# Inverse transforms stacked into 128 rows, sums with the input over 1024 columns, one PSUM tile for the convolution

**Trace summary.** How to read it: one execution, slowest core, us unless ns; L and a number is a source line. 1 busy time by engine, 2 the same in 40 slices (tenths; PEclk the granted TensorE clock), 3 DMA queues, 4 the chain that set the end, 5 groups by cost and what they waited for, 6 DMA issues and landing times. The chain is left out here.

```text
span 2292.1 us, 63040 instructions
## 1 busy us (share of the span) xinstructions
PE 1577.6 (69%) x25398; PEld 1192.3 (52%) x25398; DVE 1856.6 (81%) x3150; ACT 1379.5 (60%) x1315; POOL 554.8 (24%) x263
## 2 busy tenths in 40 slices
PE   0046565656656663345539999898998989989997
PEld 0045565555556663344536555555655555655553
DVE  7699999999999961114638898899998989889998
ACT  1477777777877850016815666566665656656665
POOL 0077777777878750000000000000000000000000
PEclk9987777777778785556669999999999999999999
DMA  7955555655556557872467999999898999989999
GB/s 313 364 205 202 197 195 194 207 193 195 196 190 210 195 209 217 292 243 59 102 120 164 254 261 257 248 254 268 247 262 239 264 249 267 245 241 261 253 269 262
DMA packets 411428, 519.28 MB, mean 227 GB/s; under 512 B 30992, under 2 KB 327184, under 8 KB 408080
## 3 DMA queue, kind: packets, MB, share of 16 engines
q1 hardware_dynamic: 266768, 371.88, 54.0%
q10 hardware_dynamic: 144384, 143.31, 22.6%
HBM read 346.27 MB, written 168.83 MB: 225 GB/s over the span
## 5 line engine op out<-in xcount | busy, mean ns | idle before, releaser
L1072 ACT ACTIVATE act_out<-c_ps,bn_shift,inv 128x1024 f32<-128x1024 f32 x256 | 307.9, 1204 | 357.1 <-PE c_ps L1148 250.7
L1122 PE MATMUL w_ps<-iw,zrow 65*128 65x256 f16 x3072 | 401.7, 283 | 100.8 <-DVE zrow L965 58.9
L422 POOL TENSOR_TENSOR g_lo<-x_or_w,g_hi 128x3584 f16<-128x3584 f32 x64 | 448.6, 7010 | 18.4 <-DVE g_hi L352 15.1
L1148 PE MATMUL c_ps<-whole,taps 128*32 128x512 bf16 x3120 | 411.7, 394 | 3.6 <-ACT act_out L1072 3.3
L1148 PE MATMUL c_ps<-split,taps 128*32 128x512 bf16 (+2 forms) x3168 | 411.7, 387 | 0.0
L1009 DVE SCALAR_TENSOR_TENSOR y<-w_ps,out_scale,y 128x512 f32<-128x512 f32 x512 | 360.1, 741 | 58.6 <-PE w_ps L1122 58.6
L1122 PEld LDWEIGHTS w_ps<-iw,zrow 65*128 65x128 f16 x3072 | 290.4, 101 | 219.5 <-DVE y L1009 97.2
L443 ACT ACTIVATE x_or_w<-x_or_w,shift,rstd 128x1024 f32<-128x1024 f32 x256 | 296.8, 1230 | 140.0 <-POOL shift L416 140.0
L1016 DVE SCALAR_TENSOR_TENSOR y<-act_out,cols,y 128x1024 f32<-128x1024 f32 x256 | 327.0, 1279 | 6.7 <-ACT act_out L1072 2.6
L323 DVE BATCH_NORM_STATS2 st<-x_or_w 128x6 f32<-128x512 f32 x512 | 309.5, 678 | 12.5 <-DMA x_or_w<-x 12.5
L521 PE MATMUL y_ps<-bh,g_hi 128*128 128x68 f16 x4096 | 246.6, 209 | 17.7 <-issue 14.1
(11 more groups left out here) (80 smaller groups left out, 1848.3 us busy)
## 6 DMA issues: line engine op xcount, KB each, us to landing
x_or_w<-x SPq DMA_DIRECT2D x64, 2048.0 KB, 9.3
y<-x SPq DMA_DIRECT2D x512, 256.0 KB, 5.8
out<-y ACTq DMA_DIRECT2D x512, 256.0 KB, 5.2
x_or_w<-w_pairs SPq DMA_DIRECT2D x64, 512.0 KB, 7.3
s<-spec SPq DMA_DIRECT2D x64, 260.0 KB, 4.4
wt<-w SPq DMA_DIRECT2D x8, 2048.0 KB, 22.8
w_pairs<-w_piece SPq DMA_DIRECT2D x16, 1024.0 KB, 4.1
spec<-so ACTq DMA_DIRECT2D x64, 138.1 KB, 4.0
```

The source lines that it names most:

```text
L422: nc.gpsimd.tensor_tensor(g_lo[:, k % 2, LO_DVE:UC, :], xin[:, k, LO_DVE:UC, :], g_hi[:, k % 2, LO_DVE:UC, :], ALU.subtract).then_inc(lo_p ...
L1072: nc.scalar.activation(act_out[:, q, :, :], c_ps[q][:, :, :], ACT.Relu, bias=shift[:, :], scale=inv[:, :]).then_inc(relu_done, 1)
L1122: ins = nc.tensor.matmul(w_ps[q % 2][:, c, :], zrow[:, i, s, h0:h0 + 4, :].rearrange("v h c -> v (h c)"), iw[0:V, l, :], start=n == 0, sto ...
L1148: ins = nc.tensor.matmul(c_ps[q][32 * r:32 * r + 32, to:to + m, :], taps[lanes, r, kx, :], tile[lanes, b:b + m, kx:kx + W], start=kx == 0, ...
```

**Timings so far.**

| what | value |
|---|---|
| median of three runs | 2304.33 us (2297.37 to 2310.89) |
| profiled execution, its span | 2293.89 us, 2292.1 us |
| VectorE (DVE) busy over the span | 1856.6 us (81%) |
| TensorE (PE) busy | 1577.6 us (69%) |
| ScalarE (ACT) busy | 1379.5 us (60%) |
| DMA moved | 519.28 MB, mean 227 GB/s |

**Computes.**

```python
# layer 1: group norm (16 groups, over pixels), then a spectral convolution:
#   Hartley transform, 64x64 middle frequencies mixed over channels, inverse transform, + bias
x = x + _L0_conv_ref(_gn(x), L0_conv_weight, L0_conv_bias)
# layer 2: group norm, sign of activations, 3x3 convolution with signs of weights,
#   batch norm with running moments, relu
x = x + _L1_conv_ref(_gn(x), L1_conv_weight, L1_conv_gamma, L1_conv_beta, L1_conv_running_mean, L1_conv_running_var)
```

**Patch.** The two parts of the spectrum are put side by side: `h_ps` and `zrow` grow from 65 to 128 lanes, so that two matmuls of `over_w` do what three did, and the four of `over_h` write the two halves of the output lanes in pairs. GpSimd now spreads the loaded spectrum into `zin`. The `w_ps` tiles take two banks each, and `add_x` has two instructions of 1024 columns in place of four of 512. `c_ps` is one tile in place of two, so a half chunk's convolution waits for relu of the half before it. In TensorE's step `over_h` moves ahead of the second half of the convolution. The store of the mixed spectrum is laid out for this.

```diff
-        h_ps = ps("h_ps", [V, OC, H])
-        w_ps = [ps(f"w_ps{i}", [128, 2, W]) for i in range(2)]
-        c_ps = [ps(f"c_ps{i}", [128, 4, W]) for i in range(2)]
+        h_ps = ps("h_ps", [128, OC, H])
+        w_ps = [ps(f"w_ps{i}", [128, 4, W]) for i in range(2)]
+        c_ps = ps("c_ps", [128, 4, W])
...
+                def spread(j, i, wait):
+
+                    pool.wait_ge(z_in[i], 64 * (j + 1))
+                    if wait:
+                        pool.wait_ge(dft_h, CHUNKS * (2 * j + i - 1))
+                    for part, to, of in ((slice(0, 2), 0, 0), (slice(0, 1), 32, 1), (slice(1, 2), 32, 0)):
+                        m = part.stop - part.start
+                        nc.gpsimd.tensor_tensor(zin[:, i, part, :, to:to + 32].rearrange("p s c m -> p (s c) m"),
+                                                z_raw[:, i, part, :, of:of + 32].rearrange("p s c m -> p (s c) m"),
+                                                nothing[:, :].unsqueeze(1).to_broadcast((128, m * C, 32)), ALU.add).then_inc(z_spread, 1)
...
-                        s = y[:, k, 2 * q:2 * q + 2, :]
-                        nc.vector.scalar_tensor_tensor(out=s, in0=w_ps[q % 2][:, :, :], scalar=out_scale[:, :], in1=s,
+                        s = y[:, k, 4 * q:4 * q + 4, :]
+                        nc.vector.scalar_tensor_tensor(out=s, in0=w_ps[q][:, :, :], scalar=out_scale[:, :], in1=s,
                                                        op0=ALU.mult, op1=ALU.add).then_inc(y_done, 1)
...
                     for c in range(OC):
-                        for n, (s, l) in enumerate(SPLIT):
-                            ins = nc.tensor.matmul(h_ps[:, c, :], zin[:, i, s, :, k * OC + c], ih[:, l, :],
-                                                   start=n == 0, stop=n == 2)
+                        for lanes_of in ((slice(0, 128), slice(0, 128)), (slice(0, 64), slice(64, 128))):
+                            for part, lanes in enumerate(lanes_of):
+                                first = lanes.stop - lanes.start == 128
+                                ins = nc.tensor.matmul(h_ps[64 * part:64 * part + 64, c, :], zin[lanes, i, part, k * OC + c, :],
+                                                       ih[lanes, part if first else 2, :], start=first, stop=not first)
...
-                        for c in range(2):
-                            h0 = 4 * (k * CB + 2 * q + c)
-                            for n, (s, l) in enumerate(SPLIT):
-                                ins = nc.tensor.matmul(w_ps[q % 2][:, c, :], zrow[:, i, s, h0:h0 + 4, :].rearrange("v h c -> v (h c)"), iw[0:V, l, :],
-                                                       start=n == 0, stop=n == 2)
+                        for c in range(4):
+                            h0 = 4 * (k * CB + 4 * q + c)
+                            rows_of = (128, 96)
+                            for l in range(2):
+                                ins = nc.tensor.matmul(w_ps[q][:, c, :], zrow[0:rows_of[l], i, l, h0:h0 + 4, :].rearrange("v h c -> v (h c)"), iw[0:rows_of[l], l, :],
+                                                       start=l == 0, stop=l == 1)
...
-                    if not first:
-                        pe.wait_ge(relu_done, QC * chunks_before(j, i, k) + q - 1)
+                    if q or not first:
+                        pe.wait_ge(relu_done, QC * chunks_before(j, i, k) + q)
...
                     if there(0):
-                        over_w(*at(0), (0, 1), wait=there(1))
+                        over_w(*at(0), (0,), wait=there(1))
                     if there(3):
                         conv(*at(3), 0, first=not there(4))
                     if there(0):
-                        over_w(*at(0), (2, 3), wait=there(1))
+                        over_w(*at(0), (1,), wait=there(1))
+                        if (m := z_with(*at(0))):
+                            over_h(m, wait=True)
                     if there(3):
                         conv(*at(3), 1, first=not there(4))
-                    if there(0) and (m := z_with(*at(0))):
-                        over_h(m, wait=True)
```

More of the change, by code:

```diff
@@ L54 @@
 RING = 4
-Z_HALVES = ((slice(0, 64), 33), (slice(64, 128), 32))
+ROOT2 = (1393, 985)
 def halves(x):
@@ L93, in constants @@
     x = np.round(np.concatenate([np.cos(th) + np.sin(th), np.cos(th) - np.sin(th)]), 15)
-    ih = np.stack(halves(x), 1)
+    hi, lo = halves(x)
+    ih = np.stack([np.tile(hi[:64], (2, 1)), np.tile(hi[64:], (2, 1)), lo], 1)
     vc = [32 - d for d in range(32)] + [0]
@@ L97, in constants @@
     w = np.arange(W)[None]
-    x = np.concatenate([np.cos(ang(F0 + np.array(vc)[:, None], w)), np.sin(ang(F0 + np.array(vs)[:, None], w))])
+    (cos_hi, cos_lo), (sin_hi, sin_lo) = (halves(np.round(f(ang(F0 + np.array(of)[:, None], w)), 15)) for f, of in ((np.cos, vc), (np.sin, vs)))
+    assert not cos_lo[0].any()
     iw = np.zeros((128, 2, W), np.float16)
-    iw[:V, 0], iw[:V, 1] = halves(np.round(x, 15))
+    iw[0:32] = cos_hi[0:32, None]
+    iw[32:63, 0] = cos_lo[1:32]
+    even = np.arange(W) % 2 == 0
+    iw[63] = np.sign(np.round(np.cos(ang(F0, np.arange(W))), 15)) * np.where(even, ROOT2[0], ROOT2[1]) / 1024
+    iw[64:96] = sin_hi[:, None]
+    iw[96:128, 0] = sin_lo
     c = p % 32
@@ L700, in mix_stage @@
             t_one = sb("t_one", [128, 2, 2, 16, 2, M], F16)
-            zf = sb("zf", [128, 2, 2, 33, C], F16)
+            zf = sb("zf", [128, 2, 2, C, 33], F16)
             v_ps = [ctx.enter_context(nc.psum_tensor(f"v_ps{i}", [128, 16, 4, C], F32)) for i in range(2)]
@@ L707, in mix_stage @@
             PICKS_ACT = 4
-            z_hi, z_lo = sem("z_hi"), sem("z_lo")
+            z_hi, z_lo, spare_set = sem("z_hi"), sem("z_lo"), sem("spare_set")
             stored = [sem(f"z_stored{i}") for i in range(2)]
@@ L713, in parts @@
                 lower, upper = slice(0, 64), slice(64, 128)
-                return ((lambda l: zf[:, i, l, 0:32, :].rearrange("p (q e) c -> p e q c", q=4), v_ps[i][:, 0:8, :, :]),
-                        (lambda l: zf[lower, i, l, 32, :], v_ps[i][lower, 8, 0, :]),
-                        (lambda l: zf[upper, i, l, 0, :], v_ps[i][upper, 8, 0, :]))
+                return ((lambda l: zf[:, i, l, :, 0:32].rearrange("p c (q e) -> p c q e", q=4), v_ps[i][:, 0:8, :, :].rearrange("p e q c -> p c q e"), 1.0),
+                        (lambda l: zf[lower, i, l, :, 32], v_ps[i][lower, 8, 0, :], 1024 / ROOT2[0]),
+                        (lambda l: zf[upper, i, l, :, 0], v_ps[i][upper, 8, 0, :], 1.0))
             def all_images(eng, pick, image):
@@ L742, in _ @@
                             sp.wait_ge(z_lo, 3 * (2 * j + i) + 3)
-                            for lanes, columns in Z_HALVES:
-                                sp.dma_start(zfreq[2 * j + i, lanes, :, 0:columns * C],
-                                             zf[lanes, i, :, 0:columns, :].rearrange("p l m c -> p l (m c)")).then_inc(stored[i], 16)
+                            sp.dma_start(zfreq[2 * j + i, :, :, :], zf[:, i, :, :, :].rearrange("p l c m -> p l (c m)")).then_inc(stored[i], 16)
                     for i in range(2):
-                        sp.wait_ge(stored[i], 32 * (NB // 2))
+                        sp.wait_ge(stored[i], 16 * (NB // 2))
                 @block.tensor
@@ L792, in image @@
                         b = 2 * j + i
-                        for n, (out, cells) in enumerate(parts(i)):
+                        for n, (out, cells, scale) in enumerate(parts(i)):
                             dve.wait_ge(z_hi, 3 * b + 3)
@@ L796, in image @@
                                 dve.wait_ge(z_lo, 3 * b + 2)
-                            nc.vector.tensor_tensor(out(1), cells, out(0), ALU.subtract).then_inc(z_lo, 1)
+                            if scale == 1.0:
+                                nc.vector.tensor_tensor(out(1), cells, out(0), ALU.subtract).then_inc(z_lo, 1)
+                            else:
+                                nc.vector.scalar_tensor_tensor(out=out(1), in0=cells, scalar=scale, in1=out(0), op0=ALU.mult, op1=ALU.subtract).then_inc(z_lo, 1)
+                    for i in range(2):
+                        ins = nc.vector.memset(zf[64:128, i, :, :, 32], 0.0)
+                    ins.then_inc(spare_set, 1)
+                    dve.wait_ge(spare_set, 1)
                     all_images(dve, pick, image)
@@ L813, in image @@
                         if not first:
-                            act.wait_ge(stored[i], 32 * j)
-                        for n, (out, cells) in enumerate(parts(i)):
+                            act.wait_ge(stored[i], 16 * j)
+                        for n, (out, cells, scale) in enumerate(parts(i)):
                             if n == 2:
                                 act.wait_ge(z_hi, 3 * b + 2)
-                            nc.scalar.copy(out(0), cells).then_inc(z_hi, 1)
+                            nc.scalar.mul(out(0), cells, scale).then_inc(z_hi, 1)
                     all_images(act, pick, image)
```

(75 more changed lines are left out.)

**Outcome.** The kernel now needs 2.4% more time.

The changed kernel took 2357.89 us (median of four runs, 2346.83 to 2368.76) against 2300.99 us for the kernel before in the same runs. The ratio is 1.0241, with a 95% interval of 1.0214 to 1.0267: slower by 2.4%, where a gain of 1% was forecast. The profiled execution's span is 2357.2 us (2292.1 us before).

What follows compares the result with a forecast made beforehand. The prediction took VectorE to bound the inverse stage, with TensorE and the DMA engines close behind. Its terms, 33 + 5 - 5 - 7 = 26 us of gain, led to 2278 us, range 2235 to 2340 us.

Steps and rivals of the forecast that it cites:

- GpSimd's spreading: Inverse stage: GpSimd's spreading of the spectrum is off the path except ahead of the first image, costing about 5 us.
- The rival that was named: Inverse stage: TensorE, waiting, gets a lower clock; convolution takes 1.99 us, 128 steps lose some 0.3 us each; 2342 us; slower 0.28.
- the ring of relu and convolution: Inverse stage, ScalarE and TensorE: 6.95 us, about 7.5 us with handovers; should just fit VectorE's step, jitter taking perhaps 7 us.
- The sum of the rest: Whole kernel: the prediction's terms, 33 + 5 - 5 - 7, give a gain of 26 us.
- The wide sums: VectorE, inverse stage: two sums of 1024 columns for four of 512 save 0.26 us a chunk, 33 us over 128 chunks.
- the stacked transforms: TensorE, inverse stage: a third fewer transforms, helping where VectorE waits for it (58.6 us in all); 5 us counted back.
- the cap: DMA engines, inverse stage: at a share near one they leave only a few per cent of gain.
- The start: Ahead of the first image: GpSimd's spreading lies on the path there and gives back about 5 us.

**Why the prediction was wrong.**

**The step that failed: GpSimd's spreading was taken to be off the path.** The prediction gave it 5 us, ahead of the first image, and put its cost in the loop at nothing without giving a reason. No other engine waits for its result in the loop, but that is not what counts. While a spreading instruction runs, VectorE's copies and its sums of two SBUF operands can be held up until it ends: a copy that takes 0.68 us alone took 4.00 us and ended 0.56 us after GpSimd's instruction did. Over 14 spreads this lengthened VectorE's untouched instructions by 62 us. With the spreading left out of the loop and all else kept, the kernel took 2274.6 us in place of 2357.9, 83 us less (80 us by the ratios to the kernel before); with the same spreading added to the kernel before, on tiles that nobody reads, that kernel went from 2301.2 to 2382.1 us, 81 us more. This is the main cause of the outcome: without it the changed kernel is 1.1% faster than before, with it 2.4% slower.

The Trainium skill says this outright on the page "SBUF — State Buffer", section "Who interferes with whom": GpSimd's SBUF ports are VectorE's second pair, which one instruction holds from its start to its end; a VectorE instruction in a two-port mode contends with GpSimd, one with two SBUF inputs contends with a GpSimd instruction that reads SBUF, and one with at most one SBUF input, outside the two-port modes, stays clear. The traces agree: the copies and the sums over `act_out` wait for the end of a GpSimd instruction, while the sums that read `w_ps` from PSUM kept 1274 ns, and those that read `h_ps` 1216 ns, with and without spreading. Of the sums over `w_ps`, 17 ran wholly beside a spreading instruction and took 1.27 to 1.28 us. The copies have one SBUF input; no row tells the mode in which they ran.

**The other 21 us of the 83** are not VectorE's own lengthening, and their division is open. The trace shows waits behind the hold-ups: idle time of VectorE ahead of the low half of `zrow` was 82.4 us, and 61.8 us without the spreading. After the hold-up at 1573 us TensorE had stood for 6.39 us, and its next transform over h took 2.89 us at a granted clock of 0.50 (the level of 1.2 GHz), where an ordinary step has 1.90 us at 1.00 (2.4 GHz); from 1590.5 us, after TensorE had been busy again without a gap, it was 1.00. The rows, from the timeline of the changed kernel:

```profile
1584.29 2.89 PE L1140 MATMUL h_ps<-ih,zin 128*64 128x256 f16 x16 [6.39 <-DVE zrow L996]
...
1617.60 1.90 PE L1140 MATMUL h_ps<-ih,zin 128*64 128x256 f16 x16
```

**The rival that was named was not it.** The prediction's own way to a slower kernel was that TensorE, waiting in the ring of relu and convolution that the single convolution tile closes, is granted a lower clock, for about 2342 us. The windows from 1340 to 2180 us of the kernel before, the changed kernel and the changed kernel without spreading in the loop, in this order (columns: window, length, busy us and instructions of TensorE, its weight loads, VectorE, ScalarE and GpSimd, granted clock, DMA share, GB/s):

```profile
1340.00:2180.00 840.00, 761.08 (x8376) 483.07 (x8365) 753.23 (x910) 522.85 (x394) 0.00 (x0) 0.95 0.95 255
```

```profile
1340.00:2180.00 840.00, 698.66 (x7537) 344.40 (x7535) 741.91 (x674) 480.41 (x371) 111.58 (x36) 0.91 0.93 241
```

```profile
1340.00:2180.00 840.00, 741.29 (x8365) 374.88 (x8357) 758.10 (x745) 531.56 (x413) 0.00 (x0) 0.96 1.00 266
```

The granted clock did fall, from 0.95 to 0.91 of full speed, a mixture of the levels of 2.4 and 1.2 GHz. But without the spreading it was 0.96 with the very same single convolution tile, and in the kernel before with the spreading added, which has two convolution tiles, it was 0.91 in the same window; so the fall came with the hold-ups. The ring itself (relu, high half of `zrow`, sign, relu, second convolution) is as long as forecast: in an undisturbed step of the changed kernel relu of the second half starts 7.3 us after the one before (7.5 us were estimated):

```profile
1547.13 1.20 ACT L1103 ACTIVATE act_out<-c_ps,bn_shift,inv 128x1024 f32<-128x1024 f32 x1 [2.27 <-PE c_ps L1180]
1547.52 0.83 ACTq L1109 DMA_DIRECT2D out<-y  x2
1548.23 1.01 ACT L1089 ACTIVATE zrow<-h_ps 128x1024 f16<-128x1024 f32 x1
...
1549.14 2.00 ACT L1097 ACTIVATE whole<-y,cut_now 128x2048 bf16<-128x2048 f32 x1
...
1554.45 1.20 ACT L1103 ACTIVATE act_out<-c_ps,bn_shift,inv 128x1024 f32<-128x1024 f32 x1 [1.79 <-PE c_ps L1180]
```

VectorE is busy for the whole of this step too (7.35 of the 7.40 us from 1547 us), so the two are level, and which of them sets the pace no run tells.

**The sum of the rest came out by luck, not term by term.** Without the spreading in the loop the gain was 26.6 us (2301.17 - 2274.57), where 26 was forecast. The wide sums saved 34 us of VectorE's time, as counted (360.1 to 326.0 us), yet little of it reached the end: with narrow sums, two convolution tiles and the old order, also without spreading, the kernel took 2282.0 us, only 7 us more (9 by the ratios). Most of the gain came with the stacked transforms, for which the prediction gave 5 us: that run, which has them and not the wide sums, is already 16 us below the kernel before. Nor did TensorE lose a third of its transforms, as the prediction had it. At a granted clock of 1.00, one over w went from about 1.48 to 1.06 us, two of them a chunk, but the one over h, now 16 matmuls in place of 12, went from 1.63 to 1.90 us; together 4.6 us a chunk became 4.0, an eighth less. The rows, first of the kernel before and then of the changed one:

```profile
1633.13 1.49 PE L1122 MATMUL w_ps<-iw,zrow 65*128 65x256 f16 x12
...
1635.96 1.63 PE L1109 MATMUL h_ps<-ih,zin 128*65 128x256 f16 x12
```

```profile
1616.61 1.06 PE L1154 MATMUL w_ps<-iw,zrow 128*128 128x256 f16 x8
1617.60 1.90 PE L1140 MATMUL h_ps<-ih,zin 128*64 128x256 f16 x16
```

In the windows from 1340 to 2180 us the DMA share without spreading is 1.00 at 266 GB/s, against 0.95 at 255 GB/s before; that the transfers swallow what VectorE saves fits this, and the prediction had named the cap, but no run tested it.

**The start was dearer than 5 us.** The pipeline began at 1216.13 us in the changed kernel's trace and at 1201.87 us before, 14 us later. The inverse stage's opening, from its first VectorE instruction (1157.05 against 1149.95 us) to the start of the pipeline, took 59.1 us in place of 51.9. These 7 us recur: in the three other runs with the same opening it took 59.0 to 59.4 us. In it TensorE waits 19.91 us for the first image's spreading, where it waited 15.64 us for a load of constants before. The other 7 us, by which the stage itself began later, recur only in part: in those three runs it began at 1151.87 to 1153.02 us, 2 to 3 us later than before.

**What to carry to other kernels.**

Work that GpSimd does beside a busy VectorE is not free, even where nobody waits for its result. Here it held up VectorE's SBUF copies and its sums of two SBUF operands, and left alone the sums with one operand in PSUM. So look up which such instructions it will overlap, and price it as time taken from them (62 us of VectorE and 80 us of the kernel here, for some 128 us of GpSimd's time in the loop). When instructions that a change did not touch become longer, compare the longest of a group with its median before its mean, and look at what the neighbouring engine ran just then. When one tile of several is undone for a test, the order of work that was chosen for the new tiles has to be undone with it: here the order alone was worth 226 us.

**What the runs showed of the hardware that was not expected.**

- A VectorE instruction held up by GpSimd is held to the end of GpSimd's instruction, not slowed in proportion: 0.68 became 4.00 us, 1.28 became 2.87 and up to 4.65 us, by the moment at which it came, and all 36 that were held in the loop ended 0.55 to 1.09 us after an instruction of GpSimd. GpSimd waits as well: its instruction of 1024 columns took 2.42 us between two copies, and 1.96 us at its shortest.
- ScalarE's queue runs ahead of the engine: in the rows of the undisturbed step above the store's issue begins at 1547.52 us, while relu runs and the high half and the sign, which precede the store in the program, have not begun. Most of the issue is hidden in this way: the next relu, at 1551.46 us, starts after 0.32 us of idle time.
